# Two sixteen-head attentions in a decoder kernel: the second half's scores moved ahead of the third set of turned weights on TensorE

### Which function is being tuned?

```python
qh = split_heads(q @ Wq + bq)          # 16 heads of 64
kh = split_heads(k @ Wk + bk)
vh = split_heads(v @ Wv + bv)
scores = einsum('bhqd,bhkd->bhqk', qh, kh) / scale
scores = where(causal, scores, -inf)
out = einsum('bhqk,bhkd->bhqd', softmax(scores), vh)
x = x + merge_heads(out) @ Wf + bf     # layer 3: no biases
```

### What does the change do?

In TensorE's `step`, the scores of the second half of batch b are issued directly behind the sums over the first half of V of batch b-1; the third set of turned weights of batch b-1 comes behind them. No other engine's order changes.

```diff
                     if tail:
                         sum_keys(prev, 1 - s, 0)
-                        turn(prev, 1 - s, 2)
                     if head:
                         scores(b, s, 1)
+                    if tail:
+                        turn(prev, 1 - s, 2)
                     if front:
                         project_k(nxt, 1 - s, 0)
                     if tail:
```

### Where does the old version spend its time?

The page is one execution under the profiler, slowest core; times in us unless marked ns, Lnnn a source line. Parts: engine busy times, 40 slices in busy tenths (PEclk is TensorE's granted clock), DMA queues, the critical chain, the costliest instruction groups (busy, mean ns, idle before and its releaser), DMA issues. The chain is left out here.

```text
span 4487.1 us, 91162 instructions
## 1 busy us (share of the span) xinstructions
PE 3392.4 (76%) x29495; PEld 2546.0 (57%) x29495; DVE 2672.9 (60%) x5581; ACT 2412.4 (54%) x9505; POOL 2130.8 (47%) x2542
## 2 busy tenths in 40 slices
PE   7969869788789799961979635576999758297366
PEld 5646535567778588851656413564888624165266
DVE  5847769856657566657968673244666523788312
ACT  5948834444334477750459521234887636197144
POOL 3534259779834233330745217104666338554343
PEclk8969989989899899985989768798999979599578
DMA  6013300100000000000000511682000023200076
GB/s 91 2 28 48 40 24 1 48 1 1 1 12 2 23 5 5 5 3 3 3 12 12 91 27 52 190 245 84 19 20 20 5 90 123 46 2 2 25 249 241
DMA packets 381091, 213.20 MB, mean 48 GB/s; under 512 B 215752, under 2 KB 357335, under 8 KB 379397
## 3 DMA queue, kind: packets, MB, share of 16 engines
q1 hardware_dynamic: 347030, 172.35, 15.3%
q0 software_dynamic: 12544, 25.39, 1.8%
q10 hardware_dynamic: 21120, 10.49, 0.8%
HBM read 156.47 MB, written 54.30 MB: 47 GB/s over the span
## 5 line engine op out<-in xcount | busy, mean ns | idle before, releaser
L2042 POOL TENSOR_TENSOR l1x_Sx<-l1x_Sx,l1x_sm 128x512 f32<-128x512 f32 x128 | 133.2, 1041 | 289.1 <-DVE l1x_sm L2217 289.1
L2057 POOL DMA_INDIRECT l3a_parts<-l2f_results,l2f_idx x128 | 132.3, 1033 | 260.8 <-SPq L2028 236.5
L2302 ACT ACTIVATE l1x_Sx<-l1x_Sx,l1x_nmx 128x128 f32<-128x128 f32 x512 | 199.3, 394 | 33.5 <-DVE l1x_nmx L2211 33.5
L2302 ACT ACTIVATE l3a_Sx<-l3a_Sx,l3a_nmx 128x128 f32<-128x128 f32 x512 | 199.4, 396 | 31.8 <-DVE l3a_nmx L2211 31.8
L2042 POOL TENSOR_TENSOR l3a_Sx<-l3a_Sx,l3a_sm 128x512 f32<-128x512 f32 x128 | 133.6, 1044 | 169.6 <-DVE l3a_sm L2217 168.0
L3121 POOL DMA_INDIRECT l2f_sorted<-l2f_XS,l2f_idx x128 | 124.8, 975 | 151.8 <-SPq L2747 110.3
L1034 PEld LDWEIGHTS l0f_acc<-l0f_d_xk,l0f_d_Z 128*128 128x128 f32 x1024 | 124.9, 191 | 114.0 <-POOL l0f_d_Z L1002 113.0
L496 ACT ACTIVATE l2x_Pr<-l2x_S,l2x_nmx 128x128 f32<-128x128 f32 x512 | 183.8, 424 | 0.5 <-DVE l2x_nmx L432 0.5
L918 ACT ACTIVATE l0x_Pr<-l0x_S,l0x_nmx 128x128 f32<-128x128 f32 x512 | 181.4, 403 | 3.5 <-DVE l0x_nmx L846 2.6
L496 ACT ACTIVATE l3f_Pr<-l3f_S,l3f_nmx 128x128 f32<-128x128 f32 x512 | 182.9, 409 | 0.0
L496 ACT ACTIVATE l0a_Pr<-l0a_S,l0a_nmx 128x128 f32<-128x128 f32 x512 | 182.5, 404 | 0.5 <-DVE l0a_nmx L432 0.5
(11 more groups left out here) (710 smaller groups left out, 11876.4 us busy)
## 6 DMA issues: line engine op xcount, KB each, us to landing
l3f_b_W<-in_l3f_we SPq DMA_DIRECT2D x72, 514.0 KB, 5.4
l2f_b_W<-in_l2f_w SPq DMA_DIRECT2D x160, 192.0 KB, 3.0
l3x_Mb<-l3x_dram_max SPq DMA_DIRECT2D x32, 512.0 KB
l2f_sorted<-l2f_blank SPq DMA_DIRECT2D x1, 10400.0 KB, 59.2
l2f_b_xb<-l2f_sorted SPq DMA_DIRECT2D x40, 260.0 KB, 3.4
l2f_results<-l2f_b_ys ACTq DMA_DIRECT2D x40, 256.0 KB, 3.8
l3f_sorted<-l3f_blank SPq DMA_DIRECT2D x1, 4680.0 KB
l3f_b_xb<-l3f_sorted SPq DMA_DIRECT2D x18, 260.0 KB, 5.5
```

The lines of the kernel that those rows point to most:

```text
L2042: pool.tensor_tensor(quad(Sx, s, q), quad(Sx, s, q), bcast_in(sm[:, s, 4 * q:4 * q + 4], P), ALU.mult).then_inc(w_done, 1)
L2057: pool.indirect_dma_start(parts[:, b % 4, i, :], None, rows[:, :], bass.IndirectOffsetOnAxis(idx[:, i, b:b + 1], 0), bounds_check=rows.sha ...
L2302: ins = nc.scalar.activation(Sx[:, s, h, :], Sx[:, s, h, :], ACT.Exp, bias=nmx[:, s, h:h + 1], accum_out=sm[:, s, h:h + 1])
```

### How long did it take before?

| quantity | value |
|---|---|
| median of 3 runs | 4498.08 us (4479.94 to 4501.25) |
| profiled execution: time / span | 4488.87 us / 4487.1 us |
| busy over the whole span: TensorE | 3392.4 us (76%) |
| VectorE / ScalarE / GpSimd | 2672.9 (60%) / 2412.4 (54%) / 2130.8 us (47%) |
| layer 1's attention: first mask to last turned weights | 1522.4 to about 1983 us |
| layer 3's attention: first mask to last turned weights | 3097.4 to about 3566 us |

### What did the forecast say?

TensorE was taken as the bound in both stages. A 0.9 us wait less 0.15 us of recovered gaps, over 62 steps, adds 46 us: 4544 us, range 4512 to 4564 us, with 0.84 on slower by over 0.5%.

### What happened to the run time?

| kernel | median us | lowest to highest | profiled: time / span |
|---|---|---|---|
| before | 4493.13 (10 runs) | 4479.94 to 4501.25 | 4488.87 / 4487.1 |
| changed | 4537.88 (10 runs) | 4533.12 to 4544.23 | 4533.26 / 4531.4 |

A forecast was written before the change was run, and what follows sets the result against it.

The forecast's parts named there:

- TensorE is the bound, so a reordering can do little good and some harm: Both stages: TensorE busy 426.5 of 430 and 434.3 of 440 us; reordering can recover only 3.5 and 5.7 us of gaps.
- The late turn shifts ScalarE's chain by its full length: ScalarE's in-order queue from the third set's copy to the fourth's: the third turn ending later shifts it by 1.1 us.
- TensorE waits 0.9 us at the second sums: TensorE's second sums over V: waiting for ScalarE's late copy of the fourth set costs about 0.9 us in every step.
- Only the visible gaps of TensorE, 0.15 us a step, come back: TensorE's batch steps in both stages: only the present gaps are recovered, taking 0.15 us a step off the 0.9 us wait.
- The sum: Two stages of 31 full steps: 0.9 less 0.15 is 0.75 us a step, 62 x 0.75 = 46 us, or 1.0%.
- The other side: Output projection: if its 0.80 us wait is real idle and ScalarE has slack, up to 0.4 us a step saved, 4473 us.

### Why was the prediction right, and where its sum was off?

**Cause of the outcome.** The third set of turned weights, moved behind the second scores, is 1.1 us late. ScalarE copies it in its fixed order, so everything behind that copy is late too: the copy of the first sums, four exponentials and the copy of the fourth set. TensorE's second sums over V (those of the second eight heads) need that last copy, and they wait 1.03 us for it in a step of layer 1. These waits come to 71.0 us in the two stages, against 8.7 us before; part of it comes back within the step, and a full step is 0.61 us longer in both layers (means over 29 steps). 62 of these are 38 us of the 44.3 us by which the profiled span grew, and the kernel goes from 4493.13 to 4537.88 us. Another 5.3 us of the span lie in the last step of layer 1, which ran at a granted clock of 0.50 where it had been 1.00. Two runs show that it is this queue. With the change kept and only the four exponentials moved ahead of the late copy on ScalarE, the kernel took 4477.22 us, 0.39% less than the kernel before. With TensorE's old order kept and only idle copies put ahead of that copy on ScalarE, it took 4532.95 us.

**Point by point.**

- *TensorE is the bound, so a reordering can do little good and some harm* held. TensorE was busy for 426.5 of 430 us in layer 1 before, and for 401.0 of 430 us after, while over the whole execution no engine's busy time grew by more than 4.2 us, but for the weight loads that overlap TensorE's matmuls (13.6 us). No work was added; the bound engine was made to wait.
- *The late turn shifts ScalarE's chain by its full length* held. In the changed kernel ScalarE sat idle for 1.46 us ahead of the copy of the third set, where it had been idle for 0.37 us: 1.09 us more. It could have worked there: the same four exponentials ran ahead of the copy when they were put there. On queues, the Trainium skill's page "TensorE: Matmul & The Clock Gate" (Architectural detail: the array is 16× 32×32, not 1× 128×128) says that ScalarE's is strictly first in, first out. This trace agrees, with the 1.46 us of idle time ahead of the copy.
- *TensorE waits 0.9 us at the second sums* held as a delay, in part by luck. In the step shown they start 6.03 us behind the first sums instead of 5.12 us: 0.91 us later (means 0.91 and 0.96 us in layers 1 and 3). The idle time shown is longer, 1.03 us, because TensorE gets there 0.20 us sooner than before. The forecast took 0.19 us off the 1.1 us, the distance between the copy's end and the sums' start before the change, as room to spare. It was hardly room: in the changed kernel, where the sums do wait, that distance is still 0.13 us (1764.04 + 0.57 to 1764.74). Only 0.06 us was spare. Most of the rest was absorbed where the forecast did not look: the copies of the third and the fourth set are 2.52 us apart, where they had been 2.62 us.
- *Only the visible gaps of TensorE, 0.15 us a step, come back* was the step that failed in size: 0.30 us a step came back in layer 1 and 0.35 us in layer 3, all from V's projection to the next first scores. Before the change the weights of the output projection had waited 0.80 us for ScalarE's copy of the second sums; in the changed kernel, with TensorE itself late, that copy is done 0.53 us before they load (1766.05 + 0.58 to 1767.16). With TensorE's order untouched and ScalarE's copy alone delayed, the same 0.30 and 0.35 us came back, so this is not the work of the earlier scores. The tighter packing around the moved turn, 0.20 us in the step shown, brings nothing here, as TensorE then only waits longer at the second sums. A row of matmuls that was 99% busy did hold such time. The Trainium skill's page "Perfetto Trace Analysis" (Per-instruction lifecycle, Tensor Engine Instruction) says that the end of a TensorE instruction is estimated by the profiler, not observed. This trace agrees: 0.12 us of idle time a step was shown in layer 1, and 0.30 us came back.
- *The sum* was too high by the step and came near the measured time with some luck: 0.75 us a step and 46 us were forecast, 0.61 us a step and 38 us were found. The kernel lost 44.8 us all the same; in the profiled execution 5.3 us of the loss lie in the last step of layer 1, at the lower clock, which the forecast did not have.
- *The other side, that the wait at the output projection is real idle time and the earlier scores save up to 25 us if ScalarE has room*, has a true premise, the 0.30 and 0.35 us above, but saves time only with another queue on ScalarE. With the four exponentials moved in both kernels, the change saves 19 us (4496.24 to 4477.22 us). Moving the exponentials in the kernel before gained nothing by itself (ratio 1.0011).

What stays open: why the clock fell in the last step of layer 1, and whether it does so in every execution; and whether the 0.30 us a step that the change saves around layer 1's output projection, once the exponentials are moved, come from the earlier mask on VectorE.

### What carries over to other kernels?

When work moves on the engine that is the bound, follow each moved result through the in-order queue of the engine that takes it up, to the place where the bound engine needs it again; compare the time of that copy's end with the start of what waits for it, and count a distance of some 0.1 us as handover, not as room. An order is a matter of both engines: the new order on TensorE lost 1.0% with ScalarE's old order and gained 0.4% with the four exponentials moved to where ScalarE had become idle. A matmul row that is 99% busy can still hold time, so compare starts with starts, and over many steps: one pair of steps gave 0.67 us here, the mean 0.61 us.

### What did the runs show of the hardware?

Two things were not expected. The handover from the end of a ScalarE copy to the start of the matmul that waits for it took 0.13 us, measured where the matmul was idle ahead of it. And cutting a block of eight scores in two around a turn cost 0.19 us a step on TensorE for the same instructions (1.87 against 1.68 us).
